# Global attention in four groups of 7, 6, 6 and 6 key steps a unit, in place of five groups of 5

**Trace summary.** One profiled execution on the slowest core, in us unless ns is written; L12 is line 12 of the kernel. 1 busy time (PEld: TensorE's weight loads), 2 busy tenths in 40 slices (PEclk: granted clock), 3 DMA queues, 4 the chain that ended last, 5 costly groups with the idle time before them and its releaser, 6 DMA issues.

```text
span 1173.2 us, 25284 instructions
## 1 busy us (share of the span) xinstructions
PE 1034.9 (88%) x10017; PEld 624.6 (53%) x10017; DVE 829.6 (71%) x1732; ACT 669.1 (57%) x1483; POOL 219.2 (19%) x258
## 2 busy tenths in 40 slices
PE   4777777647999999999999999999999999999992
PEld 3666666523445554545545554555545555668881
DVE  6799999977776666776766676666676663137785
ACT  2666666513556666666656666566665667445540
POOL 3444433310000000000000000000000001006776
PEclk9899999966999999999999999999999999999996
DMA  9440000020000000000000000000000000001223
GB/s 137 60 57 3 3 2 3 2 37 1 1 1 1 1 1 1 1 1 1 1 1 1 1 1 1 1 1 1 2 1 1 1 1 1 1 1 35 59 58 73
DMA packets 50540, 16.42 MB, mean 14 GB/s; under 512 B 46008, under 2 KB 50168, under 8 KB 50424
## 3 DMA queue, kind: packets, MB, share of 16 engines
q1 hardware_dynamic: 50210, 14.42, 7.8%
q10 hardware_dynamic: 214, 0.40, 0.1%
HBM read 11.54 MB, written 6.49 MB: 15 GB/s over the span
## 4 chain that ended last, share of the span: by engine, by line
PE 66%; DVE 14%; issue 7%; ACT 7%; POOL 2%; SPq 1%; DMA 1%; ACTq 0%; DVEq 0%; POOLq 0%
PE banks L949 23%; PE bank L938 16%; PE bank L899 6%; DVE scr L1234 5%; ACT scr L698 4%; PE banks L938 3%; PE bank L1001 3%; PE bank L1013 2%; PE bank L799 2%; PE bank L928 2%; POOL scr L504 1%; PE bank L773 1%; PE bank L1042 1%; PE banks L899 1%; DVE scr L1127 1%
## 5 line engine op out<-in xcount | busy, mean ns | idle before, releaser
L698 ACT ACTIVATE scr<-bank,sc 128x320 f32<-128x320 f32 x851 | 384.7, 549 | 138.6 <-PE bank L938 133.6
L1234 DVE TENSOR_REDUCE scr<-bank 128x1 f32<-128x512 f32 x514 | 328.0, 684 | 165.5 <-PE bank L899 134.8
L949 PE MATMUL banks<-scr,xv 128*64 128x320 f32 x2000 | 291.3, 437 | 0.0
L938 PE MATMUL bank<-scr,xt 128*128 128x320 f16 x1702 | 281.3, 301 | 8.5 <-DVE scr L1234 3.4
L938 PEld LDWEIGHTS bank<-scr,xt 128*128 128x128 f16 x1702 | 147.8, 98 | 122.9 <-DVE scr L1234 30.0
L949 PEld LDWEIGHTS banks<-scr,xv 128*64 128x64 f32 x2000 | 134.9, 136 | 119.9 <-ACT scr L698 15.3
L517 POOL TENSOR_TENSOR ln_s<-ln_s,nhalf 128x5 f32<-128x5 f32 x50 | 58.8, 1176 | 735.2 <-DVE ln_s L1074 711.4
L899 PE MATMUL bank<-xt,scr 64*128 64x512 f16 x514 | 104.1, 390 | 12.7 <-DVE scr L1234 5.7
L698 ACT ACTIVATE scr<-banks,sc 128x320 f32<-128x320 f32 x149 | 81.5, 547 | 30.7 <-PE banks L938 30.5
L1234 DVE TENSOR_REDUCE scr<-banks 128x1 f32<-128x512 f32 x86 | 58.9, 684 | 28.4 <-PE bank L899 28.3
L938 PE MATMUL banks<-scr,xt 128*128 128x320 f16 x298 | 65.8, 303 | 0.7 <-DVE scr L1234 0.2
(11 more groups left out here) (203 smaller groups left out, 1359.4 us busy)
## 6 DMA issues: line engine op xcount, KB each, us to landing
scr<-in_x SPq DMA_DIRECT2D x6, 756.0 KB, 7.8
tokens<-scr SPq DMA_DIRECT2D x20, 160.0 KB, 2.1
out<-tokens SPq DMA_DIRECT2D x55, 56.0 KB
scr<-in_x SPq DMA_DIRECT2D x2, 476.0 KB, 7.7
scr<-in_W SPq DMA_DIRECT2D x3, 256.0 KB, 4.7
scr<-in_x SPq DMA_DIRECT2D x2, 280.0 KB, 6.5
cs<-in_cst ACTq DMA_DIRECT2D x1, 338.0 KB, 4.7
wt<-in_wts SPq DMA_DIRECT2D x1, 329.0 KB, 4.4
```

The lines of the kernel that those rows point to most:

```text
L698: a.activation(p32[g % NP][:, HF * hf:HF * hf + HF], out_bank("E", i, k, hf)[:, 0:HF], ACT.Exp, scale=sc[:, 1:2]).then_inc(S["exp_ready"], 1)
L938: l = t.matmul(bk_[:, 0:HF], xt[:, kt * 128:kt * 128 + 128], q[i % 3][:, HF * hf:HF * hf + HF], start=j == 0, stop=j == 1)
L949: l = t.matmul(bank[4][64 * hf:64 * hf + 64, 0:HF], xv[:, kt, :], p32[s % NP][:, HF * hf:HF * hf + HF], start=k == 0, stop=k == TILES - 1)
L1234: v.tensor_reduce(mxk[i % 2][:, n // NKC, k:k + 1], out_bank("M", i, n, side)[:, 0:KC], AX.X, ALU.max).then_inc(S["job_used"], 1)
```

**Timings so far.**

- time, median of 3 runs: 1181.39 us (1179.41 to 1185.32)
- profiled execution: its time, its span: 1174.96 us, 1173.2 us
- TensorE (PE) matmuls busy: 1034.9 us, 88%
- VectorE (DVE) busy: 829.6 us, 71%
- ScalarE (ACT) busy: 669.1 us, 57%
- GpSimd (POOL) busy: 219.2 us, 19%
- chain that ended last: PE 66%, DVE 14%, issue 7%, ACT 7%, POOL 2%

**Computes.**

```python
def _L0_attn_ref(x, Wq, Wk, Wv):
    q = jnp.einsum('bnd,ed->bne', x, Wq)
    k = jnp.einsum('bnd,ed->bne', x, Wk)
    v = jnp.einsum('bnd,ed->bne', x, Wv)
    energy = jnp.einsum('bqd,bkd->bqk', q, k)
    scaling = jnp.asarray(x.shape[-1] ** (-0.5), x.dtype)
    att = jax.nn.softmax(energy, axis=-1) * scaling
    out = jnp.einsum('bqk,bkv->bqv', att, v)
    return out
...
h = h + _L0_attn_ref(_layernorm(h, axis=-1), L0_attn_Wq, L0_attn_Wk, L0_attn_Wv)
```

**Patch.** The 25 steps of a unit stand in four groups of 7, 6, 6 and 6 steps, by a table of starts. The pairs of maxima are dealt out anew: before, 4 pairs in each of the first seven groups and 3 in each group after; after, 5 in each of the first three groups, then 3 in each third group of a unit and 4 in the others. One pair stands before the V of a group as it did, the others behind them. The small parts of the unit before (closing norm, image sums) keep their place by step number. There are 10 buffers for exponentials, as before.

```diff
-        GROUP = 5
-        NP = 2 * GROUP
-        GROUPS = TILES // GROUP
+        STARTS = (0, 7, 13, 19, 25)
+        NP = 10
+        GROUPS = len(STARTS) - 1
...
-            per_group = [4 if g < 7 else 3 for g in range(UNITS * GROUPS)]
+            per_group = [5 if g < GROUPS - 1 else 3 if g % GROUPS == GROUPS - 2 else 4 for g in range(UNITS * GROUPS)]
...
-                work += [("E", j, GROUP * r + k) for k in range(GROUP)]
+                work += [("E", j, k) for k in range(STARTS[r], STARTS[r + 1])]
...
-                work += [("V", j, GROUP * r + k) for k in range(GROUP)]
+                work += [("V", j, k) for k in range(STARTS[r], STARTS[r + 1])]
...
                 elif kind == "V" and i >= 1:
-                    r, k = divmod(n, GROUP)
-                    if r == 1:
-                        close_norm(i - 1, k)
-                    elif (r, k) == (2, GROUP - 1):
+                    if STARTS[1] <= n < STARTS[1] + NORM - 1:
+                        close_norm(i - 1, n - STARTS[1])
+                    elif n == STARTS[3] - 1:
                         close_norm(i - 1, NORM - 1)
-                    elif (r, k) == (3, GROUP - 1) and i % UPB == 0:
+                    elif n == STARTS[4] - 1 and i % UPB == 0:
                         image_sums(i // UPB - 1)
```

**Outcome.** Run time went up by 1.2%.

The kernel with groups of 7, 6, 6 and 6 took 1195.35 us (median of 4 runs, 1192.85 to 1198.24), beside 1180.88 us for the kernel before on the same chips (1179.41 to 1185.32): a ratio of 1.0117, with a 95% interval of 1.0081 to 1.0153. The change made the kernel slower by about 14 us. The profiled executions spanned 1173.2 us before and 1193.4 us after; they lie 20 us apart and not 14, since the profiled execution of the kernel before ran faster than its timed ones, and what follows accounts for those 20 us.

The account below looks back on a forecast made before the run. TensorE was taken to bound the global attention. Twenty groups fewer, offset by four late E starts a unit, were to save some 0.5 us a unit, 10 us in all: 1172 us, 8 times in 10 between 1157 and 1189 us.

Parts of the forecast that it names:

- What a group costs: Global attention chain: ScalarE, VectorE and issue hold 15.7%, 1.16 us a group; twenty groups fewer save between nothing and 23 us.
- The late start of E: E blocks behind three pairs: six of seven banks held, each starts some 0.5 us late, then keeps pace.
- the last exponential stays out of the way of V: Before V: ScalarE needs 0.90 us a step, E and V together about 1.14 us, so no wait there.
- The other side: Unit's last maxima end just before T, starved E blocks hold back ScalarE: 0.6 us more a unit, 1193 us; slower 0.21.
- TensorE's busy share: Global attention: TensorE busy 586.88 of 600 us at full clock, so only its waits and switches between work can shrink.

**Why the prediction was wrong.**

The forecast was 1172 us, faster than before, with 1189 us as the upper end; the kernel took 1195.35 us. The main cause: TensorE, VectorE and ScalarE share seven PSUM banks, and the new order asks for more of them at once than the readers give back. Behind most V blocks (the weighted values) three pairs of maxima now hold six banks while VectorE reads them at 0.6 us each, so that the E block (the energies) behind them gets its second and third bank late. Beyond the 0.136 us at which matmuls of E follow each other unhindered, they lost 44.1 us over the global stage in place of 26.4 us, 17.7 us more; the stage grew by 18.1 us. The rest is a balance: waits elsewhere, ahead of V above all, took about what the missing seams between groups saved. The waits ahead of V come mainly from ScalarE, which reads a bank in 0.45 us where E writes one in 0.27 us, and so lags by more banks the longer the block. With the reductions and the exponentials both reading half their columns the waits nearly vanished, and the long groups were the faster ones, 1131.46 against 1139.20 us.

**What a group costs.** The forecast took the 15.7% of the chain that belonged to ScalarE, VectorE and issue as time in which TensorE waits: 5.8 us a unit, 1.16 us a group, up to 23 us to be had from twenty groups fewer. This is the step that failed: the wait was put at more than three times its size. With the reductions and the exponentials halved, the stage of the groups of 5 shrank from 737.1 to 700.8 us, so waits for those two readers had cost it about 36 us, 1.8 us a unit in place of 5.8 us, and 1.3 us of it inside E. The chain follows the work that released each step, and while it runs through another engine TensorE may well be at work. The example that the forecast gave, 1.90 us of three reductions from 626.75 us on, looks like this in the timeline of the kernel before:

```profile
626.26 0.61 PE L899 MATMUL bank<-xt,scr 64*128 64x512 f16 x4
626.75 2.48 DVE L1234 TENSOR_REDUCE scr<-bank 128x1 f32<-128x512 f32 x4 [1.78 <-PE bank L899]
...
626.80 0.99 PE L888 MATMUL bank<-xt,a 128*128 128x320 f16 x6
...
627.63 0.43 PE L938 MATMUL banks<-scr,xt 128*128 128x320 f16 x2
...
627.90 1.25 PE L938 MATMUL bank<-scr,xt 128*128 128x320 f16 x6
628.69 0.11 PEld L938 LDWEIGHTS bank<-scr,xt 128*128 128x128 f16 x2 [0.42 <-DVE scr L1234]
```

TensorE made queries (L888) and the first three banks of E in those 1.90 us; only the fourth bank, loaded at 628.69 us, came late, by some 0.26 us. With both readers halved, twenty groups fewer were worth 6.3 us of stage, 0.3 us a group and not 1.16 us.

**The late start of E.** The forecast had six of seven banks held, a start some 0.5 us late, and a block that then keeps pace; the trace shows 0.54 us, and behind the fourth bank of a block only about 3 us were lost over the whole stage. The mechanism and the size were right. But they were set against a loss before the change that was too large, and for the same reason: before, with two pairs behind V, four banks were held, and E waited mostly at its fourth bank, 26.4 us in all or 1.3 us a unit. Four starts of 0.5 us make 2.0 us a unit, which is 0.7 us more than that and not 0.5 us less: over twenty units 14 us slower in place of 10 us faster, near the 17.7 us measured. That the clump does this by itself, whatever the length of the groups, was shown in groups of 5 with all pairs behind V: 58.7 us of loss inside E, and 1199.62 us.

**ScalarE.** The forecast that the last exponential stays out of the way of V held: from the pair to V the matmuls are 0.316 us apart, before and after alike. But ahead of V stands a pair, and it needs two banks just when ScalarE's lag is largest. With two pairs there in the long groups, TensorE waited 0.48 and 0.86 us at one block, and the kernel took 1241.08 us, though some of that is the clock's (last section). With fast reductions and banks dealt to suit, where E no longer started late, the pair and F waited, and the long groups took 1176.00 us against 1149.35 us for groups of 5. So the late start of E and the wait ahead of V are two faces of one shortage: take the first away and the second grows.

**The other side.** The forecast's strongest way to a slower kernel named two things at 1193 us: E blocks starved of banks, and the unit's last maxima coming late for T. The first came true. The second did not: from E to T the matmuls are 0.23 us apart before and after.

**TensorE's busy share.** 586.88 us busy of 600 was read as a TensorE almost without room. A matmul of E is shown with 0.30 us while its neighbours start 0.136 us apart, so gaps of a tenth or two of a microsecond are covered; the kernel with both readers halved made 4393 matmuls in such a window, 4.6% more than the 4200 of the kernel before. The Trainium skill says so in "Perfetto Trace Analysis", under "Identifying the Most-Contended Engine": matmul busy share is there no good measure of how close a kernel comes to the peak, because pipelined instructions look smaller in the trace. This case agrees that the share misleads, with the 4.6%, though here the ends of matmuls are modelled and the share came out too high. The same page, under "Optimization Strategy", says that a gap that repeats on the engine that should be full can mean that there is too little SBUF or PSUM for the next tile. The waits at the second and third bank of E, 31.4 us over the stage, are such a gap, and this case agrees: with both readers halved, so that banks came back sooner, the loss inside E fell to 4.8 us.

**What to carry to other kernels.**

When writer and readers share a handful of PSUM banks, count at each seam of the order how many banks are held and how fast each reader gives them back, before lengthening blocks: here the number asked for at once cost more than the missing seams saved. A chain of waits shows what released each step, not that the bottleneck engine stood still meanwhile; a gain is to be read from the start times of that engine's own instructions. An experiment that speeds up one reader should also let the plan that deals out the buffers know, or the wait may only move to another buffer, as it did here.

**What was not expected of the hardware.**

In the long groups with two pairs ahead of V, TensorE's granted clock over 400 to 1000 us was 0.97, where it was 1.00 before and after:

```profile
400.00:1000.00 600.00, 549.39 (x3808) 292.51 (x3804) 379.37 (x712) 337.12 (x795) 29.80 (x29) 0.97 0.00 1
```

In that window nine stretches at the lower of its two levels, 1.2 GHz, fell into V blocks of 7 steps and the F just ahead of them, each of them behind such double waits. The V block of 28 matmuls at 615.56 us, behind waits of 0.48 and 0.86 us, took 5.26 us, with a granted clock of 0.76 from 615.5 to 621 us; one at the full clock took 3.99 us in the long groups with halved reductions. So part of that kernel's time is the clock's: by their start times its V matmuls took 297.2 us in the stage, beside 282.5 us in the kernel after. In the long groups with the banks dealt anew two such stretches fell into V blocks, too, and the V matmuls took 3.4 us more than in the kernel after.
